# Variance and coefficient chains on GpSimd instead of VectorE, and Toeplitz blocks in four buffers of two fills

## The chip, the cores and the metric

The kernel runs on one core of a Trainium2 chip. The metric is device time of the whole program in microseconds; a version's time is the median of its runs. A core has TensorE (matrix products into PSUM), VectorE, ScalarE, GpSimd and the queue of SP, which here only issues transfers. The traces write PE, DVE, ACT, POOL and SP for them.

## The reference, cut to what matters

The input is (256, 256, 7, 7): 256 images, 256 channels, 49 positions. Four residual layers follow each other, each behind a group norm (32 groups of 8 channels):

```
x = x + conv1x1(gn(x))          # rows of a class table picked by label
x = x + linear_attention(gn(x)) # q, k, v by 1x1; a 5x5 depthwise conv and a
                                # grouped 1x1 make a second set of q, k, v
x = x + gate(gn(x))             # see below
x = x + attention(gn(x))        # softmax over the 49 positions of an image
```

The 5x5 depthwise convolution on a 7x7 image is a 49x49 Toeplitz matrix for each of the 768 channels. The gate computes one sigmoid for each image, group and position: it finds the position with the largest group sum, compares every position with it and with the mean, weighs by a Gaussian of the distance, and standardises over the positions. Behind the gate comes the last group norm. Since the gate is the same for the 8 channels of a group, mean and variance of the gated tensor come from two sums over positions of (gate x sum) and (gate squared x sum of squares):

```
mean = 0.5/n * moment0;  var = max(0.25/n * moment1 - mean^2, 0) + 1e-5
rstd = var ^ -0.5;       shift = -mean * rstd;   scale = var * rstd + 1
```

## The kernel before, in words

The 256 images are 16 chunks of 16 images. A setup phase builds the class weights. `layer_one_phase` does the first two layers and the norm ahead of the gate and writes the result to DRAM. `gate_and_attention_phase`, called the last stage here, reads it back and does the rest.

**Layer one** is a loop over steps g, eight for each chunk in a first pass (the plain q, k, v) and eight in a second (the convolved ones). Every engine runs its own list in order and waits on semaphores. Into the steps from the middle of the first pass on are woven 256 fills: fill F multiplies 6 channel-slots of transposed data by their Toeplitz matrices (`pe_fill`, L426, twelve matrix products in the trace). Two inputs must be there. `q2`, four slots of four fills, is gathered by GpSimd (`pool_gather`, L834) from `qd`, which SP loads in blocks of 16 fills at fills with F % 16 == 2 as four transfers (`sp_load_qd`, L824). `tw`, two slots of four fills, is loaded by SP at fills with F % 4 == 0 as four transfers, one slot ahead (`sp_load_tw`, L842), after a wait until all earlier fills are done. SP's list also holds the loads of aggregated data (L863), of parts (L804) and the stores. ScalarE empties each fill's PSUM bank (L694).

**The last stage** is a loop over rounds. Chunk `it` passes through ages 0 to 5, so a round holds one step of each age, in the order that `v_round`, `g_round`, `pe_round` and `a_round` write out. What the prediction speaks of:
- VectorE, in the order of its round from the end of `moment`: `v_var` (four instructions, L1200 to L1204), `pick` (L1136), `v_coef_rows` (four, L1222 to L1226), the maximum and neg_max (L1256, L1259), gate_r (L1210), qv (L1140), the copy of coef and base (L1235, L1236), prod (L1146), share (L1264, L1265), dsum (L1151), zg (L1252), sim (L1162 to L1167, the last being the centring), hot, the sum of squares, zg, the distances (`below`, L1124), the context, pick, gate, x4 (L1275), find, x4, g_sb and moment (L1192).
- GpSimd, in its order: sstd (L1559), weighed twice (L1564, L1566), the power that makes rstd (L1571), behind which it waits for both coef_rows, gapped (L1553), rest twice (L1585, L1588) and probs (L1592).
- TensorE: `pe_coef` (L1367 to L1369) waits for coef_rows; behind it in the list stand a part of hh, the spread of gate_r, hh again, sim, gap and the second spread.
- ScalarE: rest's other half (L1491), the exponentials that wait for neg_max (L1506), the squares, gap_sim (L1455) and sums.

Of the kernel before, what the change touches and what calls it, by code (L numbers as in the profile page):

```python
# [29 lines left out]
QB_FILLS, SB_FILLS, DB_FILLS = 16, 4, 4  # L30
# [161 lines left out]
def layer_one_phase(nc, bass, mybir, ins, W, dram, chunks):  # L192
# [8 lines left out]
    with ctx:  # L201
        def sb(name, shape):
            return ctx.enter_context(nc.sbuf_tensor(name, shape, f32))
# [4 lines left out]
        def sem(name):  # L208
            return ctx.enter_context(nc.semaphore(name))
# [9 lines left out]
        tw = sb("tw", [PR, 2, 2, SB_CH, S])  # L219
# [43 lines left out]
        tw_in = [sem("tw_in0"), sem("tw_in1")]  # L263
# [152 lines left out]
        def pe_fill(pe, F):  # L416
            h, f = F // FILLS, F % FILLS
            U, SB = F // DB_FILLS, F // SB_FILLS
            if F % DB_FILLS == 0:
                pe.wait_ge(q2_ok, 2 * (U + 1))  # L420
            if F % SB_FILLS == 0:
                pe.wait_ge(tw_in[SB % 2], 64 * (SB // 2 + 1))
            wait(pe, dw_ev, F)
            for s in range(3):
                for cp in range(2):
                    mm = pe.matmul(p_dw[NP * cp:NP * cp + NP, PR * s:PR * s + PR], q2[:, U % Q2, DB_CH * cp + 3 * (f % DB_FILLS) + s, :, :].rearrange("r w q -> r (w q)"),  # L426
                                   tw[:, SB % 2, :, 6 * (F % SB_FILLS) + 2 * s + cp, :], start=True, stop=True)
            mm.then_inc(dw_mm, 1)
# [408 lines left out]
        def sp_load_tw(sp, SB):  # L837
            sb_ = SB % (FILLS // SB_FILLS)
            wait(sp, dw_mm, SB_FILLS * (SB - 1))
            for i in range(2):  # L840
                for p0, p1 in ((0, S - 1), (S - 1, S)):
                    sp.dma_start(tw[S * i + p0:S * i + p1, SB % 2, i, :, :],  # L842
                                 ins["w_toep"][p0:p1, SB_CH * sb_:SB_CH * sb_ + SB_CH, :]).then_inc(tw_in[SB % 2], 16)
# [23 lines left out]
        def sp_step(sp, g):  # L867
# [16 lines left out]
            for F in fills.get(g, ()):  # L884
                if F % SB_FILLS == 0 and F // SB_FILLS + 1 < 2 * FILLS // SB_FILLS and F > 0:
                    sp_load_tw(sp, F // SB_FILLS + 1)
                QB = F // QB_FILLS + 1
                if F % QB_FILLS == 2 and QB % (FILLS // QB_FILLS) > 0:
                    for part in range(QD_PARTS):
                        sp_load_qd(sp, QB, part)  # L890
# [8 lines left out]
        def _(sp):  # L899
# [4 lines left out]
            for SB in range(2):  # L904
                sp_load_tw(sp, SB)
# [35 lines left out]
def gate_and_attention_phase(nc, bass, mybir, W, z2_dram, out, ins, chunks):  # L941
# [11 lines left out]
    with ctx:  # L953
# [21 lines left out]
        mean = sb("mean3", [128, NQ])  # L975
# [219 lines left out]
        def v_var(v, it):  # L1195

            n = GS * S
            wait(v, "moment", it + 1)
            wait(v, "coef_rows", 2 * it)
            v_then(v, it, v.tensor_scalar(mean[:, :], moment[:, 0, :], 0.5 / n, None, ALU.mult), "var_raw", 0, 3)  # L1200
            v_then(v, it, v.tensor_tensor(mean2[:, :], mean[:, :], mean[:, :], ALU.mult), "var_raw", 1, 3)
            v_then(v, it, v.scalar_tensor_tensor(var[:, :], moment[:, 1, :], 0.25 / n, mean2[:, :],
                                                 ALU.mult, ALU.subtract), "var_raw", 2, 3)
            done(v.tensor_scalar(var[:, :], var[:, :], 0.0, 1e-5, ALU.max, ALU.add), "var_ok")  # L1204

# [6 lines left out]

        def v_coef_rows(v, it):

            wait(v, "rstd_ok", it + 1)

            wait(v, "coef_mm", it)

            def by_quarter(ap):
                return ap.unsqueeze(1).to_broadcast([128, 4, NQ])  # L1220

            v_then(v, it, v.tensor_tensor(std[:, :], var[:, :], rstd[:, :], ALU.mult), "std", 0, 2)  # L1222
            v_then(v, it, v.tensor_tensor(rstd_of[:, :, :], by_quarter(rstd[:, :]), quarter[:, :, :], ALU.mult), "std", 1, 2)
            done(v.scalar_tensor_tensor(coef_rows[:, 0, :, :], by_quarter(mean[:, :]), -1.0, rstd_of[:, :, :],
                                        ALU.mult, ALU.mult), "coef_rows")
            done(v.scalar_tensor_tensor(coef_rows[:, 1, :, :], by_quarter(std[:, :]), 1.0, quarter[:, :, :],  # L1226
                                        ALU.add, ALU.mult), "coef_rows")
# [50 lines left out]
        def v_round(v, at):  # L1278
# [5 lines left out]
            run(v_var, 3)  # L1284
            run(v_picked, 2, 1)
            run(v_coef_rows, 3)
# [280 lines left out]

        def g_root(g, it):
            wait(g, "var_ok", it + 1)

            done(g.tensor_tensor(rstd[:, :], var[:, :], W["minus_half"][:, 0:NQ], ALU.pow), "rstd_ok")  # L1571
            wait(g, "coef_rows", 2 * it + 2)
# [23 lines left out]
        def g_round(g, at):  # L1596
            def run(step, age, *more):
                if at[age] is not None:
                    step(g, at[age], *more)

            run(g_deviation, 2)
            run(g_weighed, 2)
            run(g_root, 2)
            run(g_gapped, 0)
            run(g_rest, 3, 0)
            run(g_rest, 3, 1)
            run(g_probs, 3)
# [213 lines left out]
```

## Time and profile before

| | |
|---|---|
| median of 3 runs | 2010.16 us (2007.31 to 2023.47) |
| profiled execution | 2015.16 us, its span 2013.4 us, granted clock 0.95 |
| TensorE busy | 1721.6 us, 86% |
| TensorE weight loads | 1152.4 us, 57% |
| VectorE busy | 1293.5 us, 64% |
| ScalarE busy | 972.2 us, 48% |
| GpSimd busy | 290.5 us, 14% |
| last stage | about 1585 to 2013 us; a steady round takes 23.57 us |

Busy time is what instructions occupy, and an instruction that stands still inside its own span counts as busy. Times in the timelines are microseconds from the span's start; the mean times of groups are nanoseconds. A steady round can be read off by one line's start in successive rounds, as the power (L1571) on GpSimd: 1718.93, 1742.49, 1766.05.

### The profile page before, as it was taken

The numbers are of one execution on the slowest core, as the hardware profiler recorded it, in microseconds if no ns is written. First come the engines' busy times: TensorE is split into PE (matmuls) and PEld (weight loads), VectorE is DVE, ScalarE is ACT, GpSimd is POOL, SyncE is SP. The second block draws the span as 40 slices with busy tenths as digits, with TensorE's granted clock in tenths as the row PEclk, the third lists the DMA queues.
The fourth block names the chain that finished last, engine by engine and source line by source line (L and its number), as shares of the span: only waits on it lengthen the run. The fifth ranks groups of instructions, "written<-read, shape, count | busy, mean of one in ns | idle before, by whom it ended". The sixth has DMA issues, their size and how long they took to land. (4 is left out here: it accounts for less than half of the span.)

```text
span 2013.4 us, 43093 instructions
## 1 busy us (share of the span) xinstructions
PE 1721.6 (86%) x16396; PEld 1152.4 (57%) x16396; DVE 1293.5 (64%) x2887; ACT 972.2 (48%) x2581; POOL 290.5 (14%) x269
## 2 busy tenths in 40 slices
PE   2689999999999999998778788899988368888888
PEld 1355555555565555655556566666666246666666
DVE  4677777776455655534234434787787489999984
ACT  0354554554445444554333434554454146666666
POOL 1000000001111011101111111000000134444442
PEclk9899999999999999999888889999999679999989
DMA  3112222227676576458987897654461401122101
GB/s 104 41 65 81 81 81 88 98 100 192 195 207 178 156 215 193 150 162 215 243 202 213 215 261 215 170 150 127 127 161 49 154 1 66 65 71 85 56 33 49
DMA packets 200362, 267.51 MB, mean 133 GB/s; under 512 B 108696, under 2 KB 160032, under 8 KB 200160
## 3 DMA queue, kind: packets, MB, share of 16 engines
q1 hardware_dynamic: 189760, 225.95, 39.6%
q10 hardware_dynamic: 10240, 38.54, 6.3%
q8 instruction: 134, 2.20, 0.5%
q14 instruction: 68, 0.56, 0.1%
q0 software_dynamic: 160, 0.26, 0.0%
HBM read 149.11 MB, written 115.61 MB: 131 GB/s over the span
## 5 line engine op out<-in xcount | busy, mean ns | idle before, releaser
L499 DVE TENSOR_TENSOR vk<-p_vk,mask_vo 128x512 f32<-128x512 f32 x256 | 176.5, 689 | 471.0 <-PE p_vk L392 471.0
L426 PE MATMUL p_dw<-tw,q 98*64 98x98 f32 x3072 | 196.1, 264 | 93.3 <-ACT agg_out L694 38.6
L834 POOL COPY q<-qd 98x768 f32<-98x768 f32 x128 | 109.7, 895 | 1085.2 <-DMA qd<-qkv_scratch 786.1
L667 ACT ACTIVATE half_b<-p_qkv 98x384 f32<-98x384 f32 x256 | 134.2, 524 | 241.5 <-PE p_qkv L351 228.2
L426 PEld LDWEIGHTS p_dw<-tw,q 98*64 98x64 f32 x3072 | 146.1, 141 | 157.5 <-issue 61.1
L694 ACT ACTIVATE agg_out<-p_dw 128x294 f32<-128x294 f32 x256 | 106.9, 417 | 260.1 <-PE p_dw L426 243.1
L452 PE MATMUL p_g<-o,w_proj 128*128 128x392 f32 x512 | 207.1, 530 | 3.4 <-DVE var L555 2.9
L351 PE MATMUL p_qkv<-w_qkv,half_a 128*98 128x384 f32 x512 | 191.1, 497 | 6.7 <-DVE half_a L571 6.7
L351 PE MATMUL p_qkv<-w_qkv,z_odd 128*98 128x384 f32 x512 | 190.8, 496 | 1.8 <-DVE z_odd L571 1.8
L404 PE MATMUL p_out<-vk,qr 128*49 128x136 f32 x2048 | 171.1, 288 | 8.6 <-DVE oN L514 5.5
L711 ACT ACTIVATE o<-p_turn 128x196 f32<-128x196 f32 x256 | 85.4, 334 | 167.0 <-PE p_turn L413 165.8
L1400 PE MATMUL p_b<-wv,zg 128*98 128x256 f32 x512 | 125.0, 387 | 14.5 <-ACT hh L1514 11.3
L413 PE MATMUL p_turn<-ident,oN 128*128 128x128 f32 x512 | 111.9, 302 | 19.4 <-ACT qr L686 18.8
L404 PEld LDWEIGHTS p_out<-vk,qr 128*49 128x49 f32 x2048 | 110.6, 125 | 24.4 <-issue 10.0
L452 PEld LDWEIGHTS p_g<-o,w_proj 128*128 128x128 f32 x512 | 91.9, 200 | 56.3 <-issue 16.7
L673 ACT ACTIVATE vT<-half_b,image_of 98x256 f32<-98x256 f32 x256 | 124.1, 536 | 0.0
L392 PEld LDWEIGHTS p_vk<-vT,kT 98*32 98x32 f32 x4096 | 71.0, 109 | 88.5 <-issue 84.0
L392 PE MATMUL p_vk<-vT,kT 98*32 98x66 f32 x4096 | 113.0, 227 | 3.3 <-DVE vk L503 3.2
L514 DVE TENSOR_TENSOR oN<-p_out,rden 128x256 f32<-128x256 f32 x256 | 108.6, 424 | 8.8
L351 PEld LDWEIGHTS p_qkv<-w_qkv,half_a 128*98 128x98 f32 x512 | 80.1, 172 | 56.4 <-issue 45.9
L351 PEld LDWEIGHTS p_qkv<-w_qkv,z_odd 128*98 128x98 f32 x512 | 80.2, 172 | 51.3 <-issue 45.7
L673 ACT ACTIVATE vT<-p_qkv,image_of 98x256 f32<-98x256 f32 x256 | 106.9, 474 | 0.0
(212 smaller groups left out, 3112.9 us busy)
## 6 DMA issues: line engine op xcount, KB each, us to landing
qkv_scratch<-half_b SPq DMA_DIRECT2D x32, 1176.0 KB
qd<-qkv_scratch SPq DMA_DIRECT2D x64, 588.0 KB
agg_scratch<-agg_out ACTq DMA_DIRECT2D x128, 294.0 KB, 6.0
tw<-in_w_toep SPq DMA_DIRECT2D x128, 220.5 KB
half_a<-agg_scratch SPq DMA_DIRECT2D x48, 392.0 KB, 6.8
half_b<-agg_scratch SPq DMA_DIRECT2D x48, 392.0 KB, 6.9
half_a<-in_x SPq DMA_DIRECT2D x16, 784.0 KB, 4.6
x_scratch<-xb SPq DMA_DIRECT2D x16, 784.0 KB, 4.8
```

The costliest lines, as they stand in the source:

```text
L351: mm = pe.matmul(p_qkv[r][0:PR, 0:QKV], z[c % 2][:, t, PR * w:PR * w + PR], W["w_qkv"][:, t, QKV * e:QKV * e + QKV], start=(t == 0), stop= ...
L392: mm = pe.matmul(p_vk[32 * c:32 * c + 32, 2 * VC * pr:2 * VC * pr + 2 * VC], kT[:, G % 2, pr, 32 * c:32 * c + 32], vT[:, G % 2, pr, :, c, ...
L404: mm = pe.matmul(out_of[64 * i:64 * i + S, pr, 0:VO], qr[:, G % 4, at:at + S], vk[:, G % 2, pr, i, :], start=True, stop=True)
L413: mm = pe.transpose(turned_of[:, pr, 0:128], oN[:, G % 2, pr, :], W["ident"][:, :])
L426: mm = pe.matmul(p_dw[NP * cp:NP * cp + NP, PR * s:PR * s + PR], q2[:, U % Q2, DB_CH * cp + 3 * (f % DB_FILLS) + s, :, :].rearrange("r w q ...
L452: mm = pe.matmul(bank[:, 0:HALF], W["w_proj"][:, q0 + e, 128 * m:128 * m + 128], o[:, n % 2, e, HALF * h:HALF * h + HALF], start=(e == 0), ...
L499: v.tensor_tensor(dst[:, :, 0:128].rearrange("p k (c n) -> p k c n", c=HC), src[:, :, 0:2 * D].unsqueeze(2).to_broadcast([128, 4, HC, 2 * D]),
L514: v.tensor_tensor(oN[:, G % 2, :, :].rearrange("p r (h d) -> p r h d", h=8), out_of[:, :, 0:128].rearrange("p r (h d) -> p r h d", h=8), r ...
L667: a.activation(raw[:, e, g % 4, :, r], p_qkv[r][0:PR, 0:QKV], ACT.Copy).then_inc(raw_ev, 1)
L673: a.activation(vT[:, G % 2, :, i, :, 0:2 * D], src.rearrange("r q (c n) -> r q c n", c=HC), ACT.Copy, scale=W["image_of"][:, i:i + 1]).the ...
L834: g.tensor_copy(q2[:, U % Q2, DB_CH * cp:DB_CH * cp + DB_CH, :, :].rearrange("r n w q -> r w n q"), qd[:, :, at:at + DB_CH, :]).then_inc(q ...
L1400: mm = pe.matmul(p_b[0:PR, n % 2, C * q:C * q + C], two_images(zg[it % Z3S][:, t, :], 2 * n + q), wv[:, t, :], start=(t == 0), stop=(t == ...
```

## The change

Part one: `v_var` and `v_coef_rows` leave VectorE. `g_var` (five instructions: VectorE's fused multiply and subtract becomes two) and `g_coef_rows` (five, likewise) stand in GpSimd's round directly ahead of and behind the power `g_root`, in the round in which `moment` is made. Each of their instructions but one waits for the one before it. The mean is stored with its sign changed. GpSimd's wait for coef_rows behind the power goes, since it now makes them itself. Part two: `tw` has four slots of two fills in place of two of four, so the same room; blocks are loaded at every second fill, three slots ahead, each as four transfers of half the size, and the first four before the loop. The diff in full:

```diff
--- before.py
+++ after.py
@@ -27,7 +27,8 @@
 VO = 128 + 8
 QKV = 3 * 128
 NP = 64
-QB_FILLS, SB_FILLS, DB_FILLS = 16, 4, 4
+QB_FILLS, SB_FILLS, DB_FILLS = 16, 2, 4
+TW_SLOTS = 4
 QD_PARTS = 4
 Q2 = 4
 QB_CH, SB_CH, DB_CH = 6 * QB_FILLS, 6 * SB_FILLS, 3 * DB_FILLS
@@ -216,7 +217,7 @@
         xb = sb("xb", [128, 2, KT, COLS])
         qd = sb("qd", [PR, NP // 2, QB_CH, 2])
         q2 = sb("q2", [PR, Q2, 2 * DB_CH, NP // 2, 2])
-        tw = sb("tw", [PR, 2, 2, SB_CH, S])
+        tw = sb("tw", [PR, TW_SLOTS, 2, SB_CH, S])
         agg_out = sb("agg_out", [128, 2, DB_CH, PR])
         pwbd = sb("pwbd", [128, MT, 128])
         o = sb("o", [128, 2, 2, COLS])
@@ -260,7 +261,7 @@
         xb_st = [sem("xb_st0"), sem("xb_st1")]
         raw_st = [sem("raw_st0"), sem("raw_st1")]
         qd_in, q2_ok = sem("qd_in"), sem("q2_ok")
-        tw_in = [sem("tw_in0"), sem("tw_in1")]
+        tw_in = [sem(f"tw_in{i}") for i in range(TW_SLOTS)]
         agg_st = [sem("agg_st0"), sem("agg_st1")]
         ag_in = [sem("ag_in0"), sem("ag_in1")]
         pw_in, ones_ok, blank_ok = sem("pw_in"), sem("ones_ok"), sem("blank_ok")
@@ -419,12 +420,12 @@
             if F % DB_FILLS == 0:
                 pe.wait_ge(q2_ok, 2 * (U + 1))
             if F % SB_FILLS == 0:
-                pe.wait_ge(tw_in[SB % 2], 64 * (SB // 2 + 1))
+                pe.wait_ge(tw_in[SB % TW_SLOTS], 64 * (SB // TW_SLOTS + 1))
             wait(pe, dw_ev, F)
             for s in range(3):
                 for cp in range(2):
                     mm = pe.matmul(p_dw[NP * cp:NP * cp + NP, PR * s:PR * s + PR], q2[:, U % Q2, DB_CH * cp + 3 * (f % DB_FILLS) + s, :, :].rearrange("r w q -> r (w q)"),
-                                   tw[:, SB % 2, :, 6 * (F % SB_FILLS) + 2 * s + cp, :], start=True, stop=True)
+                                   tw[:, SB % TW_SLOTS, :, 6 * (F % SB_FILLS) + 2 * s + cp, :], start=True, stop=True)
             mm.then_inc(dw_mm, 1)
 
         def pe_group(pe, what, n, k):
@@ -836,11 +837,11 @@
 
         def sp_load_tw(sp, SB):
             sb_ = SB % (FILLS // SB_FILLS)
-            wait(sp, dw_mm, SB_FILLS * (SB - 1))
+            wait(sp, dw_mm, SB_FILLS * (SB + 1 - TW_SLOTS))
             for i in range(2):
                 for p0, p1 in ((0, S - 1), (S - 1, S)):
-                    sp.dma_start(tw[S * i + p0:S * i + p1, SB % 2, i, :, :],
-                                 ins["w_toep"][p0:p1, SB_CH * sb_:SB_CH * sb_ + SB_CH, :]).then_inc(tw_in[SB % 2], 16)
+                    sp.dma_start(tw[S * i + p0:S * i + p1, SB % TW_SLOTS, i, :, :],
+                                 ins["w_toep"][p0:p1, SB_CH * sb_:SB_CH * sb_ + SB_CH, :]).then_inc(tw_in[SB % TW_SLOTS], 16)
 
         def sp_load_agg(sp, c, m):
 
@@ -882,8 +883,8 @@
             if 1 <= u <= MT and 1 <= c - chunks + 1 < chunks:
                 sp_load_agg(sp, c - chunks + 1, u - 1)
             for F in fills.get(g, ()):
-                if F % SB_FILLS == 0 and F // SB_FILLS + 1 < 2 * FILLS // SB_FILLS and F > 0:
-                    sp_load_tw(sp, F // SB_FILLS + 1)
+                if F % SB_FILLS == 0 and F // SB_FILLS + TW_SLOTS - 1 < 2 * FILLS // SB_FILLS and F > 0:
+                    sp_load_tw(sp, F // SB_FILLS + TW_SLOTS - 1)
                 QB = F // QB_FILLS + 1
                 if F % QB_FILLS == 2 and QB % (FILLS // QB_FILLS) > 0:
                     for part in range(QD_PARTS):
@@ -901,7 +902,7 @@
                 sp.dma_start(xa[n], ins["x"][n]).then_inc(x_in[n], 16)
             sp.dma_start(pwbd[:, :, :], ins["w_pw"]).then_inc(pw_in, 16)
             sp.wait_ge(blank_ok, 1)
-            for SB in range(2):
+            for SB in range(TW_SLOTS):
                 sp_load_tw(sp, SB)
             for g in range(FIRST, LAST + 1):
                 sp_step(sp, g)
@@ -972,7 +973,8 @@
         gate2 = sb("gate2", [128, QC])
         weighed = sb("weighed", [128, 2, QC])
         moment = sb("moment", [128, 2, NQ])
-        mean = sb("mean3", [128, NQ])
+        minus_mean = sb("minus_mean", [128, NQ])
+        power = sb("power", [128, NQ])
         mean2 = sb("mean2", [128, NQ])
         var = sb("var3", [128, NQ])
         rstd = sb("rstd3", [128, NQ])
@@ -1192,39 +1194,12 @@
             done(v.tensor_reduce(moment[:, :, :].rearrange("g k b -> g (k b)"),
                                  weighed[:, :, :].rearrange("g k (b s) -> g (k b) s", b=NQ), AX.X, ALU.add), "moment")
 
-        def v_var(v, it):
-
-            n = GS * S
-            wait(v, "moment", it + 1)
-            wait(v, "coef_rows", 2 * it)
-            v_then(v, it, v.tensor_scalar(mean[:, :], moment[:, 0, :], 0.5 / n, None, ALU.mult), "var_raw", 0, 3)
-            v_then(v, it, v.tensor_tensor(mean2[:, :], mean[:, :], mean[:, :], ALU.mult), "var_raw", 1, 3)
-            v_then(v, it, v.scalar_tensor_tensor(var[:, :], moment[:, 1, :], 0.25 / n, mean2[:, :],
-                                                 ALU.mult, ALU.subtract), "var_raw", 2, 3)
-            done(v.tensor_scalar(var[:, :], var[:, :], 0.0, 1e-5, ALU.max, ALU.add), "var_ok")
-
         def v_gate_r(v, it):
 
             wait(v, "rstd_ok", it + 1)
             wait(v, "gate_mm", 2 * it)
             done(v.scalar_tensor_tensor(g_image(gate_r[:, :]), g_image(gate[:, :]), 0.5, g_over(rstd[:, :]),
                                         ALU.mult, ALU.mult), "gate_r")
-
-        def v_coef_rows(v, it):
-
-            wait(v, "rstd_ok", it + 1)
-
-            wait(v, "coef_mm", it)
-
-            def by_quarter(ap):
-                return ap.unsqueeze(1).to_broadcast([128, 4, NQ])
-
-            v_then(v, it, v.tensor_tensor(std[:, :], var[:, :], rstd[:, :], ALU.mult), "std", 0, 2)
-            v_then(v, it, v.tensor_tensor(rstd_of[:, :, :], by_quarter(rstd[:, :]), quarter[:, :, :], ALU.mult), "std", 1, 2)
-            done(v.scalar_tensor_tensor(coef_rows[:, 0, :, :], by_quarter(mean[:, :]), -1.0, rstd_of[:, :, :],
-                                        ALU.mult, ALU.mult), "coef_rows")
-            done(v.scalar_tensor_tensor(coef_rows[:, 1, :, :], by_quarter(std[:, :]), 1.0, quarter[:, :, :],
-                                        ALU.add, ALU.mult), "coef_rows")
 
         def v_coef(v, it):
             wait(v, "coef_mm", it + 1)
@@ -1281,9 +1256,7 @@
                 if at[age] is not None:
                     step(v, at[age], *more)
 
-            run(v_var, 3)
             run(v_picked, 2, 1)
-            run(v_coef_rows, 3)
             run(v_max, 4)
             run(v_gate_r, 3)
             run(v_qv, 2)
@@ -1565,11 +1538,39 @@
             wait(g, "gate2", it + 1)
             done(g.tensor_tensor(weighed[:, 1, :], gate2[:, :], sums[it % ROWS][:, 1, :], ALU.mult), "weighed")
 
+        def g_then(g, it, ins_, name, k, per):
+
+            done(ins_, name)
+            wait(g, name, per * it + k + 1)
+
+        def g_var(g, it):
+
+            n = GS * S
+            wait(g, "moment", it + 1)
+            wait(g, "coef_mm", it)
+            g_then(g, it, g.tensor_scalar(minus_mean[:, :], moment[:, 0, :], -0.5 / n, None, ALU.mult), "var_raw", 0, 4)
+            g_then(g, it, g.tensor_tensor(mean2[:, :], minus_mean[:, :], minus_mean[:, :], ALU.mult), "var_raw", 1, 4)
+            g_then(g, it, g.tensor_scalar(power[:, :], moment[:, 1, :], 0.25 / n, None, ALU.mult), "var_raw", 2, 4)
+            g_then(g, it, g.tensor_tensor(var[:, :], power[:, :], mean2[:, :], ALU.subtract), "var_raw", 3, 4)
+            done(g.tensor_scalar(var[:, :], var[:, :], 0.0, 1e-5, ALU.max, ALU.add), "var_ok")
+
         def g_root(g, it):
             wait(g, "var_ok", it + 1)
-
+            wait(g, "gate_r", it)
             done(g.tensor_tensor(rstd[:, :], var[:, :], W["minus_half"][:, 0:NQ], ALU.pow), "rstd_ok")
-            wait(g, "coef_rows", 2 * it + 2)
+
+        def g_coef_rows(g, it):
+
+            wait(g, "rstd_ok", it + 1)
+
+            def by_quarter(ap):
+                return ap.unsqueeze(1).to_broadcast([128, 4, NQ])
+
+            g_then(g, it, g.tensor_tensor(rstd_of[:, :, :], by_quarter(rstd[:, :]), quarter[:, :, :], ALU.mult), "std", 0, 3)
+            done(g.tensor_tensor(coef_rows[:, 0, :, :], by_quarter(minus_mean[:, :]), rstd_of[:, :, :], ALU.mult), "coef_rows")
+            g_then(g, it, g.tensor_tensor(std[:, :], var[:, :], rstd[:, :], ALU.mult), "std", 1, 3)
+            g_then(g, it, g.tensor_scalar(std[:, :], std[:, :], 1.0, None, ALU.add), "std", 2, 3)
+            done(g.tensor_tensor(coef_rows[:, 1, :, :], by_quarter(std[:, :]), quarter[:, :, :], ALU.mult), "coef_rows")
 
         def by_b(ap):
             return ap.rearrange("p (b s) -> p b s", b=NB)
@@ -1600,7 +1601,9 @@
 
             run(g_deviation, 2)
             run(g_weighed, 2)
+            run(g_var, 2)
             run(g_root, 2)
+            run(g_coef_rows, 2)
             run(g_gapped, 0)
             run(g_rest, 3, 0)
             run(g_rest, 3, 1)

```

## Rows read from the trace of the kernel before

**Rows 1.** Windows: us, busy us and instructions of each engine, TensorE clock, DMA share, GB/s.
```profile
1748.00:1771.57 23.57, 20.93 (x198) 15.34 (x196) 22.08 (x46) 15.62 (x50) 10.74 (x9) 1.00 0.20 70
1000.00:1160.00 160.00, 126.29 (x1582) 94.87 (x1581) 59.99 (x144) 61.29 (x170) 27.26 (x32) 0.88 0.86 217
```

**Rows 2.** Timeline of VectorE, one steady round: start, us, line, operation, shapes.
```profile
1745.12 2.00 DVE L1259 TENSOR_SCALAR neg_max<-smx 98x8 f32<-98x8 f32 x1
1747.04 0.35 DVE L1210 SCALAR_TENSOR_TENSOR gate_r<-gate,rstd 128x196 f32<-128x196 f32 x1
...
1749.27 1.10 DVE L1236 TENSOR_TENSOR base<-coef,gate_mean 128x32 f32<-128x32 f32 x1
1750.29 1.78 DVE L1146 TENSOR_TENSOR prod<-z,qv 128x1568 f32<-128x1568 f32 x1
...
1752.22 0.23 DVE L1265 TENSOR_SCALAR share<-srec,gamma 98x8 f32<-98x8 f32 x1
...
1754.75 0.36 DVE L1167 SCALAR_TENSOR_TENSOR sim<-ssum,sim 128x196 f32<-128x196 f32 x1
...
1765.20 0.17 DVE L1200 TENSOR_SCALAR mean<-moment 128x4 f32<-128x4 f32 x1
...
1767.09 0.16 DVE L1222 TENSOR_TENSOR std<-var,rstd 128x4 f32<-128x4 f32 x1
...
1767.67 0.97 DVE L1256 TENSOR_REDUCE smx<-p_a 98x8 f32<-98x784 f32 x1
```

**Rows 3.** Timeline of GpSimd in the same round.
```profile
1744.28 2.82 POOL L1553 TENSOR_TENSOR gapped<-z,gate_gap 128x1568 f32<-128x1568 f32 x1 [0.78 <-DVE coef_rows L1226]
1747.05 1.69 POOL L1585 TENSOR_TENSOR rest<-zg,coef 128x784 f32<-128x784 f32 x1
1748.82 1.50 POOL L1588 TENSOR_TENSOR rest<-rest,base 128x784 f32<-128x784 f32 x1
1752.53 1.54 POOL L1592 TENSOR_TENSOR sc<-sc,share 98x784 f32<-98x784 f32 x1 [2.21 <-DVE share L1265]
...
1766.05 1.01 POOL L1571 TENSOR_TENSOR rstd<-var,minus_half 128x4 f32<-128x4 f32 x1 [4.55 <-DVE var L1204]
```

**Rows 4.** One line on VectorE: minimum, median and maximum in ns, first and last start.
```profile
L1124 DVE TENSOR_TENSOR below<-last,row_ends x16: 174/176/2802, 1605.3 to 1945.3; 128x24 f32<-128x24 f32 x16
```

**Rows 5.** Waits from 100 to 1500 us: total us, times, longest.
```profile
PE p_dw L426 <- DMA tw<-in_w_toep: 32.2, 6, 10.8
...
PE p_dw L426 <- POOL q L834: 16.7, 6, 6.8
```

**Rows 6.** GpSimd's instructions grouped by line: busy us, mean ns, idle before.
```profile
L1566 POOL TENSOR_TENSOR weighed<-gate,sums 128x196 f32<-128x196 f32 x16 | 9.8, 613 | 11.3 <-ACT gate L1483 11.3
...
L183 POOL TENSOR_TENSOR bn_std<-bn_t,minus_half 128x2 f32<-128x2 f32 x1 | 0.7, 717 | 0.0
L179 POOL TENSOR_SCALAR bn_t<-bn 128x2 f32<-128x2 f32 x1 | 0.2, 225 | 9.8 <-DMA gamma<-in_gamma 9.8
```

**Rows 7.** Timeline of TensorE in the steady round: the coefficient products.
```profile
1744.51 0.29 PE L1367 MATMUL p_stat<-coef_rows,spread_v 128*128 128x16 f32 x2
...
1745.32 0.38 PE L1369 MATMUL p_stat<-coef_rows,spread_k 128*128 128x16 f32 x2
```

**Rows 8.** Timeline of SP's queue in layer one: issue start and duration.
```profile
1022.63 1.53 SPq L842 DMA_DIRECT2D tw<-in_w_toep  x4
1024.35 7.54 SPq L824 DMA_DIRECT2D qd<-qkv_scratch  x4
...
1035.12 5.73 SPq L842 DMA_DIRECT2D tw<-in_w_toep  x4
```

**Rows 9.** Timeline of TensorE beside it: the fills.
```profile
1026.00 0.73 PE L426 MATMUL p_dw<-tw,q 98*64 98x98 f32 x12 [0.35 <-ACT agg_out L694]
...
1047.91 1.25 PE L426 MATMUL p_dw<-tw,q 98*64 98x98 f32 x12 [10.82 <-DMA tw<-in_w_toep]
...
1052.14 0.73 PE L426 MATMUL p_dw<-tw,q 98*64 98x98 f32 x12
```


## Prediction

> **What bounds the kernel now.** I read the windows first, then the timelines of VectorE and GpSimd over one steady round of the last stage, then the waits of layer one. In a steady round VectorE works 22.1 of 23.6 us, TensorE 20.9, GpSimd 10.7 [rows 1]: VectorE sets the last stage. It is not all work, though. neg_max handles 8 columns and takes 2.00 us, base handles 32 and takes 1.10 [rows 2]; both end within 0.05 us of the end of a GpSimd instruction, gapped (1744.28 + 2.82) and the second rest (1748.82 + 1.50) [rows 3]. So a VectorE instruction of such a form stands still until GpSimd's instruction is over. The comparison into `below` shows it too: 176 ns as a rule, 2802 at its worst [rows 4], when it met gapped. Reductions, and products with one input in PSUM (qv, zg, pick), run on beside GpSimd.
>
> In layer one TensorE waits for the Toeplitz block: 32.2 us in 6 waits put down to its DMA, and 16.7 in 6 put down to GpSimd's q [rows 5]. Counting the fills, the long ones of both kinds fall at fill 16k + 8, and there q is present (its four slots hold 16 fills), so I take all 48.9 us as waits for `tw`.
>
> **Part 1, off VectorE.** Eight small instructions go. The first four fill the time from 1765.20 to the power's start at 1766.05, 0.8 of it; the other four go from 1767.09 to 1767.67, 0.58, with 0.1 of waiting for rstd ahead of them [rows 2, 3]. That is 1.5 us a round, all on the engine that sets the pace. neg_max gains too: gapped will start later, so neg_max no longer meets it and needs what share, of the same form, needs: 0.23 [rows 2].
>
> **On GpSimd** the chain is five instructions, the power, five more. Tensor_scalar on two columns took 0.225 [rows 6]. A plain product: weighed, 196 columns, 0.61 [rows 6], and rest, 784 columns, 1.50 [rows 3] give 1.5 ns a column and 0.31 of foot. A link adds the wait for the one before, 0.08 (from 1748.74 to 1748.82) [rows 3]. So 0.31 a link for a tensor_scalar and 0.39 for a product. With t = 0 where the old chain began (1765.20, and one round of 23.57 earlier 1741.63): three and two links are 1.7, the power 1.0 [rows 3] with its wait, rstd at t = 2.8; then three products, an addition and a product, 1.75 (one link of them has no wait), and gate_r, which reads beside them, costs up to 0.2. coef_rows is ready at X = 4.7, where it now is at 2.5. Bounds of the unknown foot: 0.11 and 0.61. The lower is half the tensor_scalar's row, below which no GpSimd compute row lies; with it X is 3.0. The upper is weighed's whole 0.61; with it X is 8.1. I take 4.7 because these operands have 4 to 16 columns, nearest to the 0.225 row; the power on two columns is 0.72 [rows 6] but is another function.
>
> **What waits for X.** TensorE's coefficient products are queued behind coef_rows, and the second pair of hh, gate's spread and sim behind them; they take 1.2 (1744.51 to 1745.70) [rows 7]. TensorE starts them now at t = 2.9 and would idle until X; it has 2.6 us of slack in the round [rows 1], so it follows. VectorE's copy of coef comes at X + 1.2, base at X + 1.5. gapped starts at X and ends at X + 2.8. From here:
> - base has two SBUF inputs and is held until X + 2.8. prod follows back to back. At the same place now gate_r ran first and rest began behind it (1.69 against 1.50 for its twin) [rows 2, 3], so I give prod the port ahead of rest: it ends at X + 4.75 = 9.45. Now it ends at 10.4: a gain of 1.0.
> - The first rest then takes 1.5, to X + 6.25. share stands behind it and ends at X + 6.45 = 11.15, now 10.8; dsum goes with it, to X + 6.8.
> - The second rest takes 1.5, to X + 8.3, beside zg and the first part of sim, whose sum of two SBUF tiles then ends at X + 8.6. probs follows it to X + 10.0, and the centring (L1167, two SBUF inputs) is held until then: it ends at X + 10.4 = 15.1, now 13.5.
>
> From the centring on, the square, gap_sim, TensorE's sums and both x4 follow as they do now. The round grows by 1.6 us in spite of 1.5 us of instructions taken off: rest, rest and probs used to run beside qv, zg and the power, and now run beside prod, share and the centring. Thirteen rounds (of the 16 chunks' rounds those in which gapped, rest and probs all run, rest being three rounds behind) times 1.6, less a little in the first: +20 us. In the three rounds ahead and behind, the saved 1.5 and the longer chain cancel; I take nothing.
>
> A rule against this change stands in the Trainium skill, SBUF — State Buffer, section Who interferes with whom: a VectorE instruction with two SBUF inputs, or in a two-port mode, and a GpSimd instruction that reads SBUF exclude each other for the whole instruction, and the one issued first has the port. The holds of `below`, neg_max and base agree with the exclusion. By its order of issue the sum would be that of rival 2 instead of the one above.
>
> **Part 2, Toeplitz blocks.** The load for fill 16k + 8 is now issued at fill 16k + 4, behind a qd load of four 588 KB transfers issued at 16k + 2. In the block read closely: qd issued from 1024.35 for 7.5 us, tw from 1035.12 for 5.7 [rows 8], TensorE idle 10.8 until 1047.91 [rows 9]. After the change fills 16k + 8 and + 9 are loaded ahead of qd; + 10 and + 11 still behind it. So the wait moves two fills on, which are 4.2 us of TensorE's time (1047.91 to 1052.14) [rows 9]. Against this, SP must now wait at 16k + 2 until two more fills are done (1026.7 [rows 9]) and issue four transfers (1.5 [rows 8]) before qd: qd leaves 3.8 us later. A block of half the size lands some 1.0 sooner (220 KB at the 217 GB/s of the stretch [rows 1], estimated). Gain per wait 4.2 - 3.8 + 1.0 = 1.4, over twelve waits -17 us. Of 256 more issues at some 0.3 us on SP I charge nothing, since SP waits for fills between them; without that cover each wait would lengthen by up to 5.7, the time that four issues took here. The DMA engines are 86% busy there [rows 1], which leaves room for 14% of the stretch, 22 us. Bounds: nothing gained, or +12 with such issues in two or three of the waits; at best all 49. The qd block is needed first at fill 16k + 16, six fills (three times 4.2 by the same rows) behind the moved wait, which covers its later start. Other cost (eight transfers at the start): none, they lie beside layer one's first x.
>
> **Sum** against the profiled 2015.2: +20 - 17 = 2018. That execution is 5 us above the median of the runs (2010), so the forecast is 2013.
>
> **Rivals.** Each goes from the median of 2010 and takes the other part as above.
> 1. Slower: the links on GpSimd are long. With a foot of 0.45 for each, X is 6.5, the round grows by 3.4, 13 rounds by 44: +44 - 17, 2037; with the upper bound of X 5 a round, 2058. It decides where the mean link passes 0.5. For it: the power, whose rows on two and four columns (0.72, 1.01 [rows 3, 6]) leave a foot of 0.43. Against: the 0.225 row.
> 2. Order of issue decides at the port: both rests go ahead of prod. They end at X + 6.1, prod at X + 7.9, probs at X + 9.8, the sum of sim behind it and the centring at X + 11.0 = 15.7, 2.2 a round: +29 - 17, 2022. Against: gate_r passed rest. The page named above states this order.
> 3. Part 2 brings nothing because the later qd eats the two fills: +20, 2030. For it: 3.8 against 4.2.
> 4. Faster: GpSimd gives way wherever VectorE is ready, so share and the centring are not held, and prod's gain of 1.0 is left: -13 - 17, 1980. For it: gate_r passed rest. Against: neg_max and base, held in this round by instructions already under way. (The lower bound of X alone leaves the round as it is: 1993.)
> 5. Faster: nearly all waits for `tw` go, since six fills are loaded ahead and not four: +20 - 49, 1981. Against: two fills still queue behind qd.
>
> **How the numbers follow.** Forecast 0.33, rivals in order 0.19, 0.11, 0.09, 0.15, 0.13. A change under 1% (20 us) can hardly be told from none. Faster by over 1%: rivals 4 and 5, 0.28. Slower: rival 1 and most of 3, 0.26. Within: the rest, 0.46. The range leaves out the far ends of rivals 1 and 4: 1979 to 2045. The forecast's own range is 1997 to 2027.
>
> **What the changed profile would show.** The interval from moment to coef_rows on GpSimd: 4.6 to 4.8 confirms X; under 3.7 or over 5.9 gives it to a rival. neg_max at about 0.2 or a little over. prod at 1.78 directly after a held base; share near 1.4 and the centring near 1.3 us instead of 0.23 and 0.36: if both stand at the old values, the step on the port is wrong. The round: 25.1 in place of 23.57. TensorE's waits for `tw` at fill 16k + 10, in sum near 32 us; still at + 8 they would refute the order on SP.

## The result and the profile after

The changed kernel takes 2000.04 us in the median of 20 runs (the kernel before, in as many, 2009.03); the ratio is 0.9949, with a 95% interval of 0.9935 to 0.9963. So it is about 10 us faster, half a per cent, where 3 us slower had been forecast (2013 against 2010). The profiled execution has a span of 2002.9 us against 2013.4.

The two traces split this at the first gapped, the start of the last stage. It lies at 1576.8 us, before at 1598.6: layer one is 21.8 us shorter. From there to the end it is 426.1 us, before 414.8: the last stage is 11.3 us longer. Both signs were forecast; both sizes were not. The split is rough, since a single trace places the end of layer one only to some 10 us (e1 below).

The last stage first: a window of one round and a longer one of the changed kernel (columns as in [rows 1]).

```profile
1738.00:1762.30 24.30, 22.59 (x195) 16.12 (x195) 21.72 (x38) 15.71 (x49) 14.31 (x18) 0.93 0.19 68
1660.00:1880.00 220.00, 198.04 (x1743) 141.30 (x1743) 195.75 (x334) 140.92 (x442) 129.20 (x163) 0.95 0.19 67
```

A round that took 23.57 us takes 24.20, or 24.29 to 24.35 where TensorE falls to its lower clock on the way (below). VectorE runs eight instructions fewer and is busy 0.4 us less, GpSimd 3.6 us more, and the granted clock, 1.00 before, is 0.95. VectorE's timeline in that round answers to [rows 2]:

```profile
1748.21 0.97 DVE L1138 TENSOR_TENSOR pick<-z,p_rows 128x784 f32<-128x784 f32 x1
...
1750.41 0.17 DVE L1234 TENSOR_SCALAR neg_max<-smx 98x8 f32<-98x8 f32 x1
1750.87 0.36 DVE L1201 SCALAR_TENSOR_TENSOR gate_r<-gate,rstd 128x196 f32<-128x196 f32 x1 [0.28 <-POOL rstd L1560]
...
1753.77 0.24 DVE L1210 COPY coef<-p_stat 128x80 f32<-128x80 f32 x1 [0.84 <-PE p_stat L1342]
1754.05 1.17 DVE L1211 TENSOR_TENSOR base<-coef,gate_mean 128x32 f32<-128x32 f32 x1
1755.14 3.14 DVE L1148 TENSOR_TENSOR prod<-z,qv 128x1568 f32<-128x1568 f32 x1
...
1758.42 1.24 DVE L1240 TENSOR_SCALAR share<-srec,gamma 98x8 f32<-98x8 f32 x1
...
1762.11 0.36 DVE L1169 SCALAR_TENSOR_TENSOR sim<-ssum,sim 128x196 f32<-128x196 f32 x1
```

and GpSimd's to [rows 3]:

```profile
1748.27 0.24 POOL L1551 TENSOR_SCALAR minus_mean<-moment 128x4 f32<-128x4 f32 x1 [3.76 <-DVE moment L1194]
1748.59 0.20 POOL L1552 TENSOR_TENSOR mean<-minus_mean 128x4 f32<-128x4 f32 x1
...
1749.80 1.04 POOL L1560 TENSOR_TENSOR rstd<-var,minus_half 128x4 f32<-128x4 f32 x1
...
1752.17 0.22 POOL L1573 TENSOR_TENSOR coef_rows<-std,quarter 128x16 f32<-128x16 f32 x1
1752.35 2.82 POOL L1526 TENSOR_TENSOR gapped<-z,gate_gap 128x1568 f32<-128x1568 f32 x1
1755.12 1.51 POOL L1586 TENSOR_TENSOR rest<-zg,coef 128x784 f32<-128x784 f32 x1
1756.71 2.92 POOL L1589 TENSOR_TENSOR rest<-rest,base 128x784 f32<-128x784 f32 x1
1759.74 1.54 POOL L1593 TENSOR_TENSOR sc<-sc,share 98x784 f32<-98x784 f32 x1
```

The two are read side by side. neg_max is free (0.17). base ends with gapped. The first rest starts at 1755.12, prod at 1755.14: prod is held until rest ends at 1756.63 and takes 3.14 instead of 1.78. The second rest is held by prod in its turn, 2.92 instead of 1.50, and holds share, 1.24 instead of 0.23. The centring (L1169) is not held: probs began at 1759.74, beside zg and sim's first part, and was over at 1761.28.

In a steady round TensorE now idles ahead of the coefficient products, which it did not before:

```profile
1752.44 0.39 PE L1340 MATMUL p_stat<-coef_rows,spread_v 128*128 128x16 f32 x2 [1.19 <-POOL coef_rows L1573]
...
1753.58 3.14 PE L1373 MATMUL p_b<-wv,zg 128*98 128x256 f32 x8
```

and three rounds earlier, behind an idle of the same 1.19 us:

```profile
1680.90 1.95 PE L1373 MATMUL p_b<-wv,zg 128*98 128x256 f32 x8
```

The eight products of hh took 1.95 at full clock; in the later round the window from 1755 to 1758 shows a granted clock of 0.57, between the levels of 1.2 and 2.4 GHz. So the idle is followed by the half clock in some rounds, not in all. The round from 1679.66 to 1703.86, at full clock, took 24.20; the one from 1752.35 took 24.35. VectorE's holds are the same in both (prod 3.13, share 1.24), so the half clock costs the changed kernel about 0.15 us a round.

Layer one: TensorE's waits for fills, answering to [rows 5], and the fill that waits in the same block of 16 as the long wait of [rows 9].

```profile
PE p_dw L427 <- DMA tw<-in_w_toep: 14.9, 4, 4.7
...
PE p_dw L427 <- POOL q L835: 5.6, 2, 5.4
```
```profile
1039.33 1.25 PE L427 MATMUL p_dw<-tw,q 98*64 98x98 f32 x12 [2.52 <-DMA tw<-in_w_toep]
```

By the count of matrix products this fill is 170 = 16 x 10 + 10; the others put down to the DMA are 154, 186 and 218, all at 16k + 10.

48.9 us of waits became 20.5, but not all of them were for `tw`. A long wait put down to q stands in both kernels at fill 128, the first of the second half (128 fills are behind it in each), before and changed:

```profile
941.75 1.25 PE L426 MATMUL p_dw<-tw,q 98*64 98x98 f32 x12 [6.04 <-POOL q L834]
```
```profile
936.75 1.25 PE L427 MATMUL p_dw<-tw,q 98*64 98x98 f32 x12 [5.39 <-POOL q L835]
```

Without it some 43 us of waits became 15.

### The profile page after: what moved, and what is told of

The parts are those of the page before. It is cut to its first block and busy times, and to the rows that moved or that the text cites. A ratio compares the mean times of both kernels' runs of the same rounds, so it can differ in the third digit from the quotient of the medians.

```text
span 2002.9 us, 43445 instructions
## 1 busy us (share of the span) xinstructions
PE 1738.5 (87%) x16396; PEld 1158.7 (58%) x16396; DVE 1285.0 (64%) x2759; ACT 972.3 (49%) x2581; POOL 344.8 (17%) x429
## 5 line engine op out<-in xcount | busy, mean ns | idle before, releaser
L427 PE MATMUL p_dw<-tw,q 98*64 98x98 f32 x3072 | 197.7, 265 | 68.7 <-ACT agg_out L695 42.9
L1373 PE MATMUL p_b<-wv,zg 128*98 128x256 f32 x512 | 135.1, 410 | 3.6 <-DVE x L1250 3.0
L405 PEld LDWEIGHTS p_out<-vk,qr 128*49 128x49 f32 x2048 | 110.4, 125 | 24.2 <-issue 10.0
L1526 POOL TENSOR_TENSOR gapped<-z,gate_gap 128x1568 f32<-128x1568 f32 x16 | 45.2, 2822 | 372.2 <-DMA z<-z_scratch 368.3
```

The source lines that it names most:

```text
L405: mm = pe.matmul(out_of[64 * i:64 * i + S, pr, 0:VO], qr[:, G % 4, at:at + S], vk[:, G % 2, pr, i, :], start=True, stop=True)
L1373: mm = pe.matmul(p_b[0:PR, n % 2, C * q:C * q + C], two_images(zg[it % Z3S][:, t, :], 2 * n + q), wv[:, t, :], start=(t == 0), stop=(t == ...
```

## The experiments

Twelve kernels ran. "Interval" is the mean distance of the sixteen gapped, ramps included. Each ratio is to the kernel before as it ran beside that kernel; its median then was 2008 (e1 to e4), 2009 (changed, e5 to e8) or 2014 us (e9 to e12), so ratios compare better than medians.

| run | median us | ratio to before, 95% interval | first gapped, us | interval, us |
|---|---|---|---|---|
| before | 2009 | | 1598.6 | 22.29 |
| changed | 2000 | 0.9949 (0.9935 to 0.9963) | 1576.8 | 23.12 |
| e1 chains alone | 2021 | 1.0069 (1.0042 to 1.0095) | 1588.9 | 23.28 |
| e2 blocks alone | 1990 | 0.9905 (0.9875 to 0.9934) | 1571.9 | 22.29 |
| e3 four links more | 2029 | 1.0102 (1.0070 to 1.0135) | 1569.2 | 24.96 |
| e4 rests short | 1992 | 0.9898 (0.9859 to 0.9936) | 1575.8 | 22.62 |
| e5 hh first | 2000 | 0.9945 (0.9922 to 0.9968) | 1573.3 | 23.12 |
| e6 hh first, rests short | 1969 | 0.9791 (0.9764 to 0.9818) | 1572.9 | 21.20 |
| e7 hh first, rests moved | 1983 | 0.9861 (0.9828 to 0.9894) | 1579.0 | 21.54 |
| e8 qd spread | 1981 | 0.9855 (0.9831 to 0.9878) | 1563.7 | 23.10 |
| e9 e7 and e8 | 1962 | 0.9735 (0.9673 to 0.9797) | 1563.7 | 21.40 |
| e10 e2 and e8's edit | 1968 | 0.9781 (0.9722 to 0.9841) | 1547.7 | 22.27 |
| e11 e10, rests moved | 1960 | 0.9746 (0.9686 to 0.9806) | 1555.7 | 21.67 |
| e12 e11, neg_max on ScalarE | 1951 | 0.9685 (0.9627 to 0.9743) | 1561.9 | 20.74 |

**The two parts alone.** e1 is the changed kernel with these constants:

```diff
-QB_FILLS, SB_FILLS, DB_FILLS = 16, 2, 4
-TW_SLOTS = 4
+QB_FILLS, SB_FILLS, DB_FILLS = 16, 4, 4
+TW_SLOTS = 2
```

> The chains on GpSimd alone, Toeplitz blocks as before. Theory (port): a steady round of 24.3 us as in the changed kernel against 23.57, so some 11 us slower than the kernel before (2020), all behind the first gapped. Rival (the chains gained, the blocks gained less): at or under the kernel before.

e2 is the kernel before with the diff's lines on `tw` and nothing of the last stage.

> Toeplitz blocks in four buffers alone, chains on VectorE. Theory: layer one ends some 21 us earlier, the last stage stays at 415 us: about 1988. Rival (part of the gain needs the other change): under 15 us gained.

The chains alone cost 0.69%, 14 us; the blocks alone give 0.95%, 19 us. Together that makes 0.27% gained where 0.51% was measured, which the intervals cover. In both cases the theory held. The change as a whole is a gain because its blocks give more than its chains cost. One caution: the first gapped of e1 lies 10 us ahead of the kernel before's, though layer one is the same code. From e8 to e12, five kernels with the same layer one, it lies anywhere from 1547.7 to 1563.7. A single trace places layer one's end only to that much, and its gain is better taken from the ratio of e2. The length of the last stage is steadier: 428.3 us in e1, 414.9 in e2, against 414.8 before. One thing e2 does not part: the blocks are both half as large and loaded further ahead, and which of the two gives the 19 us was not tried.

**How much the length of the chain costs.** e3:

```diff
             g_then(g, it, g.tensor_scalar(std[:, :], std[:, :], 1.0, None, ALU.add), "std", 2, 7)
+            for k in range(4):
+                g_then(g, it, g.tensor_scalar(std[:, :], std[:, :], 1.0, None, ALU.mult), "std", 3 + k, 7)
```

> The changed kernel with four more tensor_scalar links (times one) ahead of the last coef_rows on GpSimd, so X is 1.2 to 1.3 us later. Theory (the chain sets when base, prod and all behind them start): the round grows by 1.2 us, 13 rounds by 16 us, 2016. Rival (VectorE's own work sets the round and the chain is hidden): under 3 us.

1.0102 against 0.9949: 31 us more, twice what the theory gave and far from the rival. Seven of twelve steady rounds went from 24.2 to some 27.15, 2.9 us for a chain 1.26 longer; GpSimd's instructions have the same durations as in the changed kernel, so the port alone gives no more than the 1.26. The rest is at TensorE:

```profile
1707.71 0.39 PE L1340 MATMUL p_stat<-coef_rows,spread_v 128*128 128x16 f32 x2 [2.38 <-POOL coef_rows L1575]
...
1709.56 3.71 PE L1373 MATMUL p_b<-wv,zg 128*98 128x256 f32 x8
1713.20 1.68 PE L1294 MATMUL p_rows<-gate_r,spread 64*128 64x196 f32 x8
```

It idles 2.38 us, then hh and the spread run at about half speed (3.71 and 1.68; 1.95 and 0.94 at full clock), and VectorE waits ahead of sim. The rounds that follow show the two apart:

```profile
1814.73 0.40 PE L1340 MATMUL p_stat<-coef_rows,spread_v 128*128 128x16 f32 x2 [2.38 <-POOL coef_rows L1575]
...
1815.87 1.95 PE L1373 MATMUL p_b<-wv,zg 128*98 128x256 f32 x8
1817.75 0.94 PE L1294 MATMUL p_rows<-gate_r,spread 64*128 64x196 f32 x8
```

The idle is the same 2.38, the clock is full, VectorE does not wait ahead of sim, and the round takes 25.4: 1.2 over the changed kernel's 24.20, which is the theory's amount. Four more rounds took 25.4 to 25.6; in three of them hh ran at half clock (3.33 to 3.58), but the spread did not. So the longer chain costs its own length, and the other 1.7 us of a 27.15 round come only where the half clock lasts into the spread.

**What the port costs.** e4 shortens GpSimd's two rests, on the changed kernel, leaving out 15 of 16 images of their half:

```diff
-            dst = by_b(rest[it % Z3S][:, 0, :])
+            dst = by_b(rest[it % Z3S][:, 0, :])[:, 0:1, :]
```

> The changed kernel with both rest instructions of GpSimd on one image of 16 (the other 15 images of that half of rest stay at zero), so that they hold the port for some 0.3 us each. Theory: prod falls from 3.14 to 1.8 us and share from 1.24 to 0.23, the round from 24.3 to about 22, 13 to 16 rounds make 30 us or more: 1965 to 1970. Rival (GpSimd's work on the port costs VectorE nothing): within 5 us of the changed kernel.

This missed. The holds went as expected (prod 1.90, share 0.23), but of twelve steady rounds only five fell, to 22.74; seven stayed at 24.4. The five are those in which hh took 1.95, at full clock; in the seven it took 2.86 or more. Five times 1.46 us are most of the 8 to 10 us gained. VectorE now waited somewhere else. Its waits from 1640 to 1915 us in e4:

```profile
DVE sim L1164 <- PE p_stat L1286: 12.7, 7, 1.8
DVE coef L1210 <- PE p_stat L1342: 9.7, 11, 1.1
```

So there are two chains from coef_rows to sim: gapped, base, prod, share on the port, and the coefficient products, hh, gate's spread, hh and sim on TensorE. The seven waits for sim, 1.8 us each, are those of the seven long rounds. At full clock TensorE's chain allows a round of 22.74 and has 1.46 us to spare beside the port's 24.20; at half clock it allows 24.4, as long as the port's. The theory had left it out. e5 and e6 test that with one swap in TensorE's list, on the changed kernel and on e4:

```diff
-            run(pe_coef, 2)
             run(pe_hh, 3, 2)
+            run(pe_coef, 2)
```

> The changed kernel with one swap in TensorE's round: the third part of hh ahead of the coefficient products, so that TensorE works while GpSimd's chain runs. Theory (two chains start at coef_rows and are nearly as long: the port's and TensorE's; TensorE's idle 1.2 us there also precedes its stretches at half clock): the idle and the half clock in steady rounds vanish, but the port's chain stays, so the round falls from 24.4 only to 24.2 or less: 2 to 6 us gained. Rival (TensorE's wait alone sets the round): 24.4 falls by the whole 1.2, 15 us or more.

> The same swap, and both rest instructions of GpSimd on one image of 16 (the other 15 stay at zero). Theory: with both chains shortened the round falls to some 22.5 us, 1970 or less, where rests alone gave no shorter steady round. Rival (a third limit, VectorE's work with its hand-overs, lies at 24): no more than 5 us under the run with short rests alone.

e5 changes nothing measurable, 0.9945 against 0.9949, where 2 to 6 us had been expected. Its clock from 1660 to 1880 rose from 0.95 to 0.99 and TensorE's wait for coef_rows is gone; the port still sets 24.2. e6 removes both, and the time falls by 31 us from e5, the round to 21.95 (gapped at 1693.26, 1715.22, 1737.17). Short rests alone gave 8, the swap alone nothing, both 31: that is what two chains in parallel look like. The swap does two things at once, it moves work ahead of the coefficient products and it keeps the clock up; by e4's rounds the clock is worth 1.65 us of a round (24.4 to 22.74) and what is left is 0.8 (22.74 to 21.96).

**A place for the rests.** e7, on e5, all work kept:

```diff
+            if at[0] is not None:
+                wait(g, "last", at[0] + 1)
+            run(g_rest, 3, 0)
+            run(g_rest, 3, 1)
             run(g_var, 2)
...
             run(g_gapped, 0)
-            run(g_rest, 3, 0)
-            run(g_rest, 3, 1)
```

> The same swap, and GpSimd's two rests moved whole from behind gapped to ahead of the variance chain, released by last, where VectorE works on PSUM inputs and reductions. Theory: prod and share are not held any more (1.78 and 0.23 us), the chain starts some 0.4 later, the round is 22.5 to 23.0: 1975 to 1985. Rival (the rests hold other instructions of VectorE there, or the chain is pushed back by 1.5): no gain.

The theory held: 1983 us, and a round of 22.3, a little under the 22.5 expected.

```profile
1725.14 1.17 DVE L1211 TENSOR_TENSOR base<-coef,gate_mean 128x32 f32<-128x32 f32 x1
1726.24 1.78 DVE L1148 TENSOR_TENSOR prod<-z,qv 128x1568 f32<-128x1568 f32 x1
...
1728.16 0.23 DVE L1240 TENSOR_SCALAR share<-srec,gamma 98x8 f32<-98x8 f32 x1
```
```profile
1738.52 1.50 POOL L1586 TENSOR_TENSOR rest<-zg,coef 128x784 f32<-128x784 f32 x1 [1.08 <-DVE last L1114]
1740.10 1.50 POOL L1589 TENSOR_TENSOR rest<-rest,base 128x784 f32<-128x784 f32 x1
1741.68 0.24 POOL L1551 TENSOR_SCALAR minus_mean<-moment 128x4 f32<-128x4 f32 x1
```

```profile
1740.55 0.56 DVE L1194 TENSOR_REDUCE moment<-weighed 128x8 f32<-128x392 f32 x1
```

Both rests run at their bare 1.50 beside x4, g_sb, moment, which need no second SBUF input. moment is ready at 1741.11, the second rest ends at 1741.60, so the chain starts 0.5 us later than it could; that is far less than prod and share gain.

**What is left of the waits for tw.** e8 on the changed kernel:

```diff
-                if F % QB_FILLS == 2 and QB % (FILLS // QB_FILLS) > 0:
-                    for part in range(QD_PARTS):
-                        sp_load_qd(sp, QB, part)
+                if F % QB_FILLS in (2, 4, 6, 8) and QB % (FILLS // QB_FILLS) > 0:
+                    sp_load_qd(sp, QB, F % QB_FILLS // 2 - 1)
```

> The changed kernel with the four qd transfers of a block issued one each at fills 16k + 2, 4, 6 and 8 instead of all at + 2. Theory (the waits for tw that are left, 20 us, come from loads queued behind 2.4 MB of qd): they fall under 8 us and layer one is 10 to 15 us shorter. Rival (the DMA engines' rate is the limit, 86 to 88% busy): the wait only moves to q, under 4 us.

The ratio falls from 0.9949 to 0.9855, 19 us, more than expected.

```profile
PE p_dw L427 <- POOL q L835: 8.7, 2, 7.8
PE p_dw L427 <- DMA tw<-in_w_toep: 2.4, 3, 1.1
```

Waits for tw are at 2.4 us; the 8.7 are nearly one wait of 7.8 at the start of the second 128 fills, the one that stood there before too (6.04). Loads had waited behind the 2.4 MB of qd, and the DMA engines' rate was not the limit: from 1000 to 1160 us they moved 236 GB/s in the changed kernel and 257 in e8. In e8 they are near it: their busy share in that window went from 0.88 to 1.02, as good as full.

**Versions that beat both.** e9 joins e7 and e8. e10 leaves the chains on VectorE, with the blocks and the spread qd. e11 adds the moved rests to it, ahead of the power. e12 adds:

```diff
-            done(v.tensor_scalar(neg_max[:, :, :], smx[:, :, :], -1.0, None, ALU.mult), "neg_max")
+                done(a.activation(neg_max[:, :, :], smx[:, :, :], ACT.Copy, scale=-1.0), "neg_max")
```

> The changed kernel with the three edits that gained or were neutral: hh ahead of the coefficient products, rests ahead of the chain, qd transfers spread. Theory (layer one and the last stage add up): 1.4% + 0.9% under the kernel before, about 1963 to 1968. Rival (earlier ends of layer one are given back at the start of the last stage): 1975 or more.

> Chains left on VectorE as before the change, Toeplitz blocks in four buffers, qd transfers spread. Theory: the last stage keeps its round of 23.57, layer one is as in the run with qd spread: 1967 to 1972, some 12 us under the changed kernel with qd spread. Rival (without the chains' move the gain of the blocks is given back): 1980.

> As the run before, and GpSimd's rests ahead of the power, released by last. Theory: base is not held by the second rest any more (0.9 us), neg_max is still held by gapped (1.8 us): the round falls from 23.57 to 22.7, 1955 to 1960. Rival (moving the chains was what made room for the rests, so with them on VectorE the move gains nothing): round 23.5.

> As the run before, and neg_max made by ScalarE ahead of its exponentials instead of by VectorE, so that gapped holds nothing before base. Theory (the port's hold of neg_max is the last one on VectorE's path): 1.8 us less, down to TensorE's 21 to 21.5, 1935 to 1945. Rival (gapped then holds gate_r instead, or TensorE sets the round): 0 to 0.5 us a round.

e9 came out a little better than expected (1962, with 1963 to 1968 forecast), e10 inside what was expected, e11 at its edge (a round of 22.97, not 22.7). In e11 base is free as forecast (0.19), but the second rest, from 1738.94 to 1740.44, now holds the first instruction of VectorE's chain:

```profile
1739.97 0.49 DVE L1200 TENSOR_SCALAR mean<-moment 128x4 f32<-128x4 f32 x1
```

It took 0.17 before, and the 0.3 are what the round misses. e10 against e8 agrees with e1: the chains on GpSimd cost 0.7%, though the two intervals overlap a little; the steady rounds, 23.56 against 24.2 to 24.3, say it more clearly. With the rests moved, e9 and e11 differ by nothing measurable in time (0.9735 and 0.9746), while the round is shorter with the chains on GpSimd and hh first (22.32 against 22.97). e12 fell short: a round of 21.60 and 9 us instead of 15 to 25, and TensorE, at 20.9 of 21.6 busy, is near its own end. The trace shows where some of it went:

```profile
1742.09 3.75 POOL L1555 TENSOR_TENSOR gapped<-z,gate_gap 128x1568 f32<-128x1568 f32 x1 [0.78 <-DVE coef_rows L1226]
```
```profile
1741.93 0.97 DVE L1257 TENSOR_REDUCE smx<-p_a 98x8 f32<-98x784 f32 x1
1742.81 0.35 DVE L1210 SCALAR_TENSOR_TENSOR gate_r<-gate,rstd 128x196 f32<-128x196 f32 x1
```

gapped is 0.93 longer than its 2.82, as if it had waited for gate_r, which itself stood behind smx. base then stands until gapped ends and takes 0.85. One round of e12 went the other way, gapped (from 1806.88) at its bare 2.82 and gate_r held:

```profile
1807.60 2.32 DVE L1210 SCALAR_TENSOR_TENSOR gate_r<-gate,rstd 128x196 f32<-128x196 f32 x1
```

gapped and gate_r exclude each other, and either may pay; that gapped would hold gate_r, the rival's first condition, came in this one round.

## Why the prediction was wrong, point by point

The step that failed is the term +20 for the last stage, a round that grows by 1.6 us; it grew by 0.63 at full clock and 0.78 at half, and the chains alone cost 14 us. Most of that is X, taken as 4.7 where it measured 4.18: with it the prediction's own sum gives 1.1 a round, +14, and with -17 beside it the other sign.

- **The eight instructions, neg_max, base:** right. 1.5 us left VectorE's round, neg_max fell from 2.00 to 0.17, base stayed held (1.17).
- **The length of the chain, X:** mis-sized. Forecast 4.7 with a foot of 0.31 for a product; products took 0.20 to 0.22 (the first behind the power 0.39, held by gate_r), tensor_scalars 0.22 to 0.24 as in [rows 6]. From 1748.21 to 1752.39 X is 4.18, in neither the range that was to confirm it nor the one that was to give it to a rival. The line through 196 and 784 columns did not hold down to 4. This is 0.5 us of the round.
- **prod ahead of rest:** wrong. Rest had the port first. In [rows 2] and [rows 3] gate_r began 0.01 us before rest, here rest began 0.02 before prod. The Trainium skill, SBUF — State Buffer, Who interferes with whom, has whichever issues first keep the pair; both cases agree with that. The reading of back-to-back order as a precedence was mine. Rival 2, which took the skill's order, put both rests ahead of prod; only one went, and prod had begun before the second.
- **share and the centring:** share held as forecast (1.24, near 1.4 forecast), but by the second rest; the centring not at all. With rest taken first and X shorter, probs ended at t = 13.07, before the centring's start at 13.9. So the centring ended at t = 14.26 and not 15.1; before it was 13.48. That 0.78 is what this round grew by.
- **Luck in these two:** from X on, the centring was to end 10.4 later and ended 10.1 later. prod held by the rest cost what the free centring gave back, so the prediction came near here by two errors that cancel.
- **TensorE follows, since it has 2.6 us of slack:** true at full clock, where the round is 24.20 with TensorE's idle and 24.19 without it (e5). At half clock it is not: slack over a round is not slack on the path from coef_rows to sim, and the clock that falls behind the idle takes it away. It cost 0.15 us a round here, but some 1.7 in seven rounds each of e3 and e4; in e4 it hid what the shorter rests gave.
- **The rounds ahead and behind, taken as nothing:** the second and third interval of gapped grew by 3.0 us together (26.16 to 27.66, 18.63 to 20.11), and the stretch behind the last gapped shrank by 1.3.
- **Part 1 in sum:** forecast +20, measured +14 (e1).
- **Part 2, all 48.9 us as waits for `tw`:** misread. 6.04 of them stood at fill 128, which is not at 16k + 8 and waits for q; it stayed.
- **Part 2, the gain:** the wait moved to 16k + 10 as forecast. The waits fell by 28 where 17 was forecast (20.5 left against 32), and part of that came back as waits on ScalarE's emptying (42.9 against 38.6) and elsewhere, so that -19 us (e2) stands beside -17: near, though the gain per wait was under-sized. e8 shows that the queue behind qd was the cause of what was left.
- **Sum:** +20 - 17 was taken where +14 - 19 held. Two terms of opposite sign of nearly the same size left the sign of the result to their errors.

## What to carry to other kernels

Moving small work from VectorE to GpSimd is paid at the shared port: list, for each long GpSimd instruction, which VectorE instructions with two SBUF inputs (or of neg_max's form) it will now lie beside, and put the long ones where VectorE reads PSUM or reduces; here that gained 0.8% (e7 against e5), where the move of the chains alone had cost 0.7%. When a result is made later, follow every engine that starts from it, not only the one that sets the pace, and test two suspected chains together, since removing either alone shows little. When only some rounds answer to an edit, look at what those rounds have in common, here the clock. A small load needed soon must not be queued behind a big one needed late: cut the big one and weave it in.

## What the runs showed of the hardware that was not expected

- A GpSimd product on 4 to 16 columns took 0.20 to 0.22 us and 0.08 to the next link, close to VectorE's 0.16 to 0.18. The first product behind the power took 0.39 wherever gate_r, with its two SBUF inputs, had begun 0.04 us before it. In one round of e7 gate_r came later, at 1926.09, and the product took 0.21, so the 0.39 is a hold at the port and not a cost of following the power:

```profile
1925.49 0.21 POOL L1569 TENSOR_TENSOR rstd_of<-rstd,quarter 128x16 f32<-128x16 f32 x1
```

- An idle of 1.2 us on TensorE ahead of the coefficient products was followed in some rounds by the half clock, and so was one of 2.38 (e3: hh took 1.95, full clock, at 1815.87 and 1866.84 and 3.3 to 3.7 in the other steady rounds); from 1660 to 1880 us the mean granted clock was 1.00 before, 0.95 changed, 0.92 in e3 and 0.99 in e5, where the idle ahead of these products was gone.
- gapped took 3.75 in e12, in all but one of its steady rounds, where gate_r stood ready on VectorE behind a reduction, though gate_r had not begun; in that one round gapped took 2.82 and gate_r 2.32. In the kernel before, neg_max stood there, which waited for that reduction, and gapped took 2.82. That a VectorE instruction already handed over claims the port would explain the 3.75; it was not tried by itself and stays open.
- Some steady rounds were 1.3 us longer, one of twelve in the changed kernel and in e5, two each in e1 and e8, with VectorE's second pick waiting 1.1 us for TensorE. What starts them was not found.
